# Four broadcast rows move behind the first scores in a four-layer graph network, with new counts of filler products

**Profiler page.** How to read it: one execution, slowest core, us unless ns; L and a number is a source line. 1 busy time by engine, 2 the same in 40 slices (tenths; PEclk the granted TensorE clock), 3 DMA queues, 4 the chain that set the end, 5 groups by cost and what they waited for, 6 DMA issues and landing times.

```text
span 1052.6 us, 24664 instructions
## 1 busy us (share of the span) xinstructions
PE 1026.2 (97%) x8126; PEld 1004.8 (95%) x8126; DVE 738.7 (70%) x3193; ACT 840.3 (80%) x2540; POOL 752.2 (71%) x1011
## 2 busy tenths in 40 slices
PE   7899999999999999999999999999999999999995
PEld 5689999999999999999999999999999999999994
DVE  4786777776777767677776767777676777777643
ACT  2587888888888888888888888888888888888762
POOL 2676778777777777777777777777777777777762
PEclk9899999999999999999999999999999999999998
DMA  6100010011111001111100011110011111000000
GB/s 196 31 21 22 21 31 11 23 31 31 31 32 31 11 22 31 31 32 31 32 8 25 31 32 31 31 31 7 26 31 32 31 31 32 17 15 2 11 12 31
DMA packets 39555, 30.83 MB, mean 29 GB/s; under 512 B 2434, under 2 KB 39426, under 8 KB 39427
## 3 DMA queue, kind: packets, MB, share of 16 engines
q1 hardware_dynamic: 39136, 29.11, 9.3%
q10 hardware_dynamic: 292, 0.15, 0.1%
HBM read 20.86 MB, written 8.39 MB: 28 GB/s over the span
## 4 chain that ended last, share of the span: by engine, by line
PE 94%; DVE 3%; POOL 2%; ACT 1%; issue 1%; ACTq 0%; POOLq 0%; DVEq 0%
PE bank_c L692 28%; PE bank_d L692 24%; PE bank_a L692 20%; PE bank_b L692 7%; PE bank_c L881 3%; PE bank_c L894 2%; PE bank_a L983 1%; PE bank_b L685 1%; PE bank_d L685 1%; PE bank_d L708 1%; PE bank_d L703 1%; PE bank_b L703 1%; PE bank_a L703 1%; PE bank_b L708 1%; PE bank_a L708 1%
## 5 line engine op out<-in xcount | busy, mean ns | idle before, releaser
L496 POOL TENSOR_TENSOR h_l<-h_s,h_h 128x512 fp32r<-128x512 f32 x128 | 163.7, 1290 | 12.6 <-ACT h_h L1267 12.6
L1661 DVE SCALAR_TENSOR_TENSOR h_s<-elu,bank_c 128x512 f32<-128x512 f32 x128 | 87.3, 685 | 71.2 <-POOL elu L517 70.6
L1235 ACT COPY proj<-bank_c 128x344 f32<-128x344 f32 x192 | 86.3, 450 | 63.1 <-PE bank_c L692 61.1
L692 PE MATMUL bank_c<-p_t,proj 128*128 128x128 f32 x1024 | 134.1, 278 | 1.9 <-ACT p_t L1255 1.2
L692 PEld LDWEIGHTS bank_c<-p_t,proj 128*128 128x128 f32 x1024 | 122.2, 191 | 3.9 <-ACT p_t L1255 2.3
L435 POOL TENSOR_TENSOR norm_rstd<-norm_var_eps,half_c 128x2 f32<-128x2 f32 x160 | 110.4, 696 | 8.0
L517 POOL TENSOR_SCALAR elu<-elu 128x512 f32<-128x512 f32 x128 | 78.7, 624 | 43.0 <-ACT elu L1260 42.9
L692 PE MATMUL bank_d<-wo_h,h_h 128*128 128x258 f32 x512 | 104.7, 286 | 0.0
L692 PE MATMUL bank_d<-wo_l,h_h 128*128 128x258 f32 x512 | 102.9, 282 | 0.0
L692 PE MATMUL bank_c<-wh_h,xt_h 128*128 128x344 f32 x384 | 101.6, 345 | 1.0 <-DVE h_s L1661 0.5
L1249 ACT ACTIVATE p<-z,neg_max 128x128 f32<-128x128 f32 x256 | 100.3, 409 | 0.0
(11 more groups left out here) (193 smaller groups left out, 3304.2 us busy)
## 6 DMA issues: line engine op xcount, KB each, us to landing
xt_s<-x_t_in_dram SPq DMA_DIRECT2D x64, 128.0 KB, 2.2
x<-x_in_dram SPq DMA_DIRECT2D x32, 256.0 KB, 3.2
out_dram<-result SPq DMA_DIRECT2D x32, 256.0 KB, 3.3
wh_stage<-wh_in_dram SPq DMA_DIRECT2D x4, 256.0 KB, 4.8
h_s<-wo_in_dram SPq DMA_DIRECT2D x1, 1024.0 KB, 8.7
p<-w_t_in_dram SPq DMA_DIRECT2D x1, 512.0 KB, 7.2
p_t<-ff_in_dram SPq DMA_DIRECT2D x2, 256.0 KB, 6.7
w_s<-w_in_dram SPq DMA_DIRECT2D x1, 256.0 KB, 2.9
```

The lines of the kernel that those rows point to most:

```text
L496: pool.tensor_tensor(h_l[:, h, :, :, :], h_s[:, h, :, :, :], h_h[:, h, :, :, :].bitcast(F32), ALU.subtract).then_inc(h_lo, 1)
L692: last = nc.tensor.matmul(dst, left, right, start=(opens and not adds and k == 0), stop=(closes and k == len(pairs) - 1))
L1235: nc.scalar.copy(proj3[:, b, third * FILL:(third + 1) * FILL], (bank_c1 if k else bank_c0)[:, 0:FILL]).then_inc(head_proj_kept, 1)
L1661: nc.vector.scalar_tensor_tensor(h_s[:, h, :, :, :].rearrange("p c b n -> p (c b n)"), elu3[:, h % 2, :], 0.0, (bank_c0, bank_c1)[h % 2][: ...
```

**Timings so far.**

- median of 3 runs: 1053.7 us (1053.43 to 1053.84)
- profiled execution, its own time: 1054.39 us
- its span: 1052.6 us
- TensorE busy: 1026.2 us, 97%
- ScalarE / GpSimd / VectorE busy: 840.3 (80%) / 752.2 (71%) / 738.7 us (70%)
- chain of waits that ended last: TensorE 94%, VectorE 3%, GpSimd 2%, ScalarE 1%, issue 1%

**Reference program.**

```python
x = layernorm(x + L0(x))   # Wh = x W; softmax(mask(leaky(e_src + e_dst))) @ Wh, slope 0.2
x = layernorm(x + L1(x))   # the same with W to 128 columns; output is concat(attention @ h, h)
x = layernorm(x + L2(x))   # deg * (x Wi^T + b) + adj @ (x Wj^T)
x = layernorm(x + L3(x))   # 4 heads of attention -> elu -> attention over W_out -> elu -> FFN, sum, layernorm, gamma
# in L3, for every head:
Wh = einsum('bnf,hfo->bhno', x, W_heads)
e = leaky(Wh @ a[:, :O] + (Wh @ a[:, O:]).T, 0.01)   # masked by adj, softmax, @ Wh
```

**Patch.** The orders of all five engines' lists are set anew, and the list now starts at another point of the pipeline, so that many steps have their lag one smaller and stand at the other end. In the first units: the rows of heads 0, 1 and 2, which were broadcast in turns 0 and 1, ahead of the first `a_project`, and that of head 3 (turn 3) come in two pairs, one behind the first `a_scores` (turn 2) and one ahead of the first `b_transpose` (turn 3). VectorE's `attend_l1` and `degree_bias` move to turn 0. The spare products, without the 5 at the very start, go from 83 to 70. Every step that computes the result is still emitted once for every unit.

```diff
-LAST_LAG = 9
+LAST_LAG = 11
...
             def turn(u):
-                u.unit(0, 4, spare, 3, bank_c0, HEAD_READ)
...
-                u.unit(0, 4, spare, 2, bank_c0, HEAD_READ)
...
+                u.unit(30, 6, spare, 10, bank_b0)
+                u.unit(31, 6, spare, 13, bank_b0)
...
+                u.at(3, spread_head, 2)
+                u.at(3, spread_head, 3)
+                u.unit(0, 3, spare, 5, bank_b1, L1_READ)
+                u.at(3, b_transpose)
...
+                u.unit(0, 3, spare, 3, bank_b1, L1_READ)
+                u.unit(1, 3, spare, 3, bank_c0, HEAD_READ)
+                u.at(3, b_project)
+                u.unit(31, 5, spare, 3, bank_b0)
...
+                u.unit(0, 2, spare, 1, bank_a1)
+                u.early(2, a_project)
                 u.unit(31, 6, spare, 11, bank_b0)
-                u.unit(30, 6, spare, 8, bank_b0)
...
-                u.unit(0, 3, spare, 15, bank_b1, L1_READ)
-                u.early(3, b_transpose)
...
-                u.at(3, spread_head, 3)
-                u.unit(1, 3, spare, 2, bank_c0, HEAD_READ)
...
-                u.at(1, spread_head, 1)
...
-                u.unit(31, 5, spare, 2, bank_b0)
...
-                u.at(1, spread_head, 2)
...
-                u.unit(31, 6, spare, 10, bank_b0)
...
-                u.unit(0, 2, spare, 6, bank_a1)
-                u.early(2, a_project)
...
+                u.early(2, a_scores)
+                u.at(2, spread_head, 0)
+                u.at(2, spread_head, 1)
...
-                u.unit(30, 6, spare, 2, bank_b0)
-                u.unit(31, 6, spare, 6, bank_b0)
+                u.unit(31, 6, spare, 7, bank_b0)
...
-                u.unit(1, 2, spare, 5, bank_c0, HEAD_READ)
-                u.unit(0, 2, spare, 9, bank_b1, L1_READ)
+                u.unit(0, 2, spare, 4, bank_b1, L1_READ)
+                u.unit(1, 2, spare, 7, bank_c0, HEAD_READ)
                 u.early(2, a_turn)
...
-                u.at(0, spread_head, 0)
-                u.unit(0, 3, spare, 2, bank_c0, HEAD_READ)
...
+                u.unit(0, 3, spare, 3, bank_c0, HEAD_READ)
...
-                u.at(1, attend_l1)
+                u.at(0, attend_l1)
...
-                u.at(2, degree_bias)
+                u.at(0, degree_bias)
```

More of the change, by code:

```diff
@@ L401, in turn @@
             def turn(u):
-                u.late(3, load_next_xt)
-                u.at(0, load_heads)
+                u.at(4, load_out)
+                u.early(8, store)
+                u.at(0, load_l2)
+                u.late(11, store)
+                u.at(4, load_vectors)
+                u.main(8, store)
+                u.at(1, load_heads)
+                u.early(3, load_next_xt)
+                u.late(2, load_next)
+                u.early(3, load_next)
                 u.at(3, load_ff)
-                u.late(8, store)
-                u.early(9, store)
                 u.main(2, load_next_xt)
[L408 to L415, removed]
+                u.main(2, load_next)
+                u.late(1, load_next_xt)
             run_turns(turn)
@@ L577, in turn @@
-                u.late(3, rstd, norm1)
[L578 to L585, removed]
+                u.main(3, variance_eps, norm1)
+                u.main(6, variance_eps, norm3)
+                u.main(3, rstd, norm1)
@@ L586, in turn @@
+                u.at(3, low_ff, 0)
+                u.late(3, rstd, norm1)
                 u.main(6, rstd, norm3)
                 u.late(5, c_head_low, 3)
-                u.early(6, variance_eps, norm3)
+                u.early(6, rstd, norm3)
+                u.main(3, b_low)
+                u.main(2, a_gate)
+                u.late(3, b_bias)
+                u.late(7, shift, norm4)
+                u.main(1, a_low)
                 u.late(3, b_low)
+                u.early(3, b_low)
+                u.early(4, c_bias)
@@ L590, in turn @@
                 u.late(6, variance_eps, norm3)
-                u.early(3, rstd, norm1)
-                u.early(2, a_gate)
-                u.early(6, rstd, norm3)
+                u.late(2, a_gate)
+                u.main(4, c_bias)
                 u.late(6, rstd, norm3)
[L595 to L598, removed]
+                u.early(2, variance_eps, norm0)
+                u.late(4, c_normalise, 0)
@@ L634, in turn @@
[L634 to L645, removed]
+                u.main(4, c_normalise, 0)
@@ new lines, in turn @@
+                u.main(2, rstd, norm0)
+                u.late(5, d_normalise)
+                u.early(5, d_normalise)
+                u.early(4, c_normalise, 0)
+                u.at(4, low_out_columns)
+                u.main(6, variance_eps, norm4)
+                u.main(5, d_normalise)
+                u.early(4, c_normalise, 1)
+                u.at(3, low_out, 0)
+                u.main(6, rstd, norm4)
+                u.main(4, c_normalise, 1)
+                u.late(4, c_normalise, 1)
@@ new lines, in turn @@
+                u.at(2, low_heads, 0)
+                u.late(3, variance_eps, norm2)
+                u.early(1, a_low)
+                u.main(3, variance_eps, norm2)
+                u.late(5, d_elu_less)
+                u.early(3, variance_eps, norm2)
+                u.main(3, rstd, norm2)
+                u.early(5, d_elu_less)
+                u.late(3, rstd, norm2)
+                u.main(5, d_elu_less)
+                u.main(4, c_elu_less, 0)
+                u.late(5, d_output_low)
@@ L646, in turn @@
+                u.late(4, c_elu_less, 0)
+                u.early(3, rstd, norm2)
+                u.main(5, d_output_low)
+                u.early(4, c_elu_less, 0)
+                u.late(6, variance_eps, norm4)
+                u.early(5, d_output_low)
+                u.main(4, c_elu_less, 1)
+                u.late(4, c_elu_less, 1)
+                u.late(6, rstd, norm4)
+                u.late(4, c_head_low, 0)
                 u.early(6, rstd, norm4)
-                u.main(6, rstd, norm4)
@@ L660, in turn @@
-                u.late(4, c_head_low, 1)
[L661 to L665, removed]
+                u.late(4, c_elu_less, 2)
+                u.late(5, d_relu_low)
+                u.early(5, d_relu_low)
+                u.at(3, low_out, 1)
+                u.early(4, c_elu_less, 2)
+                u.early(4, c_elu_less, 3)
@@ new lines, in turn @@
+                u.at(3, low_head_columns)
+                u.main(4, c_elu_less, 2)
+                u.main(5, d_relu_low)
+                u.at(2, low_heads, 1)
+                u.early(4, c_head_low, 0)
+                u.late(4, c_elu_less, 3)
+                u.main(4, c_elu_less, 3)
+                u.at(3, low_ff, 1)
+                u.early(4, c_head_low, 1)
+                u.main(6, shift, norm4)
+                u.late(4, c_head_low, 1)
+                u.main(4, c_head_low, 1)
+                u.early(4, c_head_low, 2)
@@ L667, in _ @@
+                u.early(6, shift, norm4)
+                u.main(4, c_head_low, 2)
+                u.early(2, variance_eps, norm1)
+                u.early(2, rstd, norm1)
+                u.early(1, a_gate)
+                u.early(4, c_head_low, 3)
+                u.at(1, low_l2)
+                u.main(4, c_head_low, 3)
+                u.early(5, variance_eps, norm3)
             pool.memset(ident[:, :], 0.0).then_inc(made, 1)
@@ L1064, in turn @@
-                u.late(6, d_ff1)
+                u.late(6, d_mix)
+                u.early(6, d_turn)
+                u.main(6, d_turn)
+                u.at(3, spread_head, 2)
+                u.at(3, spread_head, 3)
+                u.unit(0, 3, spare, 5, bank_b1, L1_READ)
+                u.at(3, b_transpose)
+                u.at(5, c_turn, 0)
+                u.main(6, d_mix)
+                u.late(5, c_turn, 1)
+                u.early(6, d_mix)
+                u.main(5, c_turn, 1)
+                u.early(5, c_turn, 1)
@@ new lines, in turn @@
+                u.unit(0, 3, spare, 3, bank_b1, L1_READ)
+                u.unit(1, 3, spare, 3, bank_c0, HEAD_READ)
+                u.at(3, b_project)
+                u.unit(31, 5, spare, 3, bank_b0)
+                u.at(5, c_mix, 0)
+                u.late(3, b_scores)
+                u.early(3, b_scores)
+                u.at(5, c_mix, 1)
+                u.main(3, b_scores)
+                u.main(2, a_project)
+                u.unit(0, 2, spare, 1, bank_a1)
+                u.early(2, a_project)
@@ L1065, in turn @@
+                u.unit(31, 6, spare, 11, bank_b0)
+                u.late(6, d_ff1)
+                u.early(6, d_ff1)
+                u.late(2, a_project)
+                u.main(6, d_ff1)
                 u.early(6, d_ff1_low)
-                u.main(6, d_ff1)
                 u.main(6, d_ff1_low)
+                u.early(5, c_mix, 2)
                 u.main(5, c_mix, 2)
+                u.late(6, d_ff1_low)
+                u.late(2, a_scores)
                 u.main(2, a_scores)
-                u.unit(0, 2, spare, 6, bank_a1)
@@ L1102, in turn @@
```

(295 more changed lines are left out.)

362 lines of the change are left out of this document (48 added, 314 removed).

**After the run.** The kernel needs nearly the same time, 0.47% less.

The changed kernel takes 1049.76 us (median of 6 runs, 1047.21 to 1050.87) against 1053.9 us (6 runs, 1053.43 to 1056.29) for the kernel before: ratio 0.9953, 95% interval 0.9938 to 0.9968. The medians lie 4.1 us apart; by the ratio it is 5.0 us (3.4 to 6.5). The profiled execution took 1049.45 us, its span is 1047.7 us against 1052.6, 4.9 us shorter; the profiled execution of the kernel before, 1054.39 us, was 0.5 us above its median. The time lies inside the predicted range. It did not come from where the prediction put it.

A forecast was written before the change was run, and what follows sets the result against it. TensorE was taken to bound the kernel, busy for 300.00 of 300 us in the middle; 3.8 - 0.6 - 0.2 = 3 us from the filling, with perhaps 0.1 at the end, gave 1050.7 us, range 1047.0 to 1054.5.

The forecast's parts named there:

- a new order of the middle units can win nothing and only bring stalls: Middle units: TensorE is busy 300.00 of 300 us at full granted clock, so reordering gains nothing and can only add stalls.
- the first projection starts near 8.4 us, 3.8 us earlier: Start: with head 2's row and all but one spare product gone from ahead, the projection starts 3.8 us earlier than 12.20.
- the slow clock costs the projection 0.6 us and the rows and spares behind the scores 0.2 us: Start: slow TensorE lengthens the first projection some 0.6 us; two rows and 4 spares before the weights' turn cost 0.2 us.
- let the clock stay as it was: After x1's transposes: projection pairs take 0.63 us, 0.43 start to start, at a low clock, which was assumed to stay unchanged.
- its 0.2 us: Between first scores and the turn of the weights: two rows and 4 spares give back 0.2 us of the gain.
- the 3 us: Filling of the pipeline: net gain of 3.8 - 0.6 - 0.2 = 3 us, which every later unit follows.
- the end gains perhaps 0.1 us: End of the kernel: perhaps 0.1 us gained from unchanged work.

The follow-up runs named there:

- the first edit: The kernel before with c_project 4 placed behind b_conv_project 0, not ahead of it, in the middle units: 1051.54 us against 1053.7, ratio 0.9979.

**Why the prediction was right in sum and wrong in place.**

The prediction was 3 us, all from the filling of the pipeline, nothing from the middle and perhaps 0.1 us from the end; it said 1050.7 us, and 1049.76 were measured. That the sum came so near is luck: the filling brought less in the median, and the middle and the end, put at nothing or next to it, brought more.

- **That a new order of the middle units can win nothing and only bring stalls: wrong, and this is the larger part of the result.** The step rested on products that were busy for 300.00 of 300 us at full clock. There was a wait all the same: in each middle unit the fifth head product (`c_project` 4) waited about 0.10 us until ScalarE had copied the one before it out of the same bank. The record of a waiting product follows the last one without a gap and is longer, so neither the busy share nor the list of waits shows it; the weight load that starts with its product and not 0.11 us ahead of it does, and the pair that takes 0.42 us from start to start and not 0.31. With that product moved alone in the old kernel, behind the high part of a convolution's projection, the period fell from 30.73 to 30.64 us and the time by 2.2 us (ratio 0.9979, 0.9969 to 0.9988). Put back alone in the new kernel, the period rose from 30.61 to 30.72 us and the time by 2.1 us. This wait is the main cause of the gain, about half of it (4.1 us by the medians, 5.0 by the ratio).

- The Trainium skill, "Perfetto Trace Analysis", "Identifying the Most-Contended Engine", says that TensorE's matmul busy share is not a good measure of how close one is to the limit, since pipelined instructions look smaller in the trace, and to use the busy share of the weight loads, beside the share of peak arithmetic. The traces agree: from 200 to 500 us the products are busy for 300.00 us in all kernels, and the loads for 298.07 us before, 298.93 after and 298.04 with the product put back. The loads do not rank every pair, though: that last kernel has the lowest of the three and a period of 30.72 us, against 30.73 before.

- **That the first projection starts near 8.4 us, 3.8 us earlier: right.** It started at 8.34 us and not 12.20, and so far the mechanism was as described: one row and the spares had stood ahead of operands that were there at 8 us.

- **That the slow clock costs the projection 0.6 us and the rows and spares behind the scores 0.2 us, so that 3 us are left: this term was mis-sized.** The projection ran about 1 us longer, so the first scores came 2.91 us earlier; at the turn of the first attention weights 0.77 us was left, at x1's transposes 0.25 us. The weights were ready at 14.90 us, and their turn began at 17.93, behind two rows of 3.78 us and 8 spare records of 2.08 us, both at half rate (0.21 us from one spare record to the next, and 0.11 at full rate; the profile prints a granted clock of 1.00 here, so the rate is read from the products); before, the spares held it only from 17.55 to 18.70 us. In another execution with the same start TensorE was at full rate from 11.74 to about 14.7 us: the two rows took 1.98 us and the transposes began at 22.62 us, 2.5 us earlier than before and not 0.25. The prediction let the clock stay as it was, and its 0.2 us is of the right size only where the rows and spares behind the scores run at the higher rate (in that other execution the turn began 0.4 us behind the weights). In the profile of the changed kernel the start won 1.2 us at unit 3, and that only since the stretch at a granted clock of 0.50 (1.2 GHz) ended at 30.1 and not at 33.3 us, so that all but the beginning of unit 1's projection ran at 2.4 GHz.

- The start alone, put into the old kernel, won 1.1 us by the ratio (0.9990, 0.9980 to 0.9999) and 1.7 by the medians, and its fastest execution, the profiled one, was 3.5 us ahead at unit 3. The first scores of unit 3 start at 73.9 to 74.2 us in three profiles with the old start, and at 73.01, 70.98, 70.78 and 70.67 us in four with the new one; the last three are of executions at or near the fastest of their kernels. So the 3 us are there in some executions and not in the typical one. The spread of the changed kernel, 1047.21 to 1050.87 us, is as wide as that. The Trainium skill, "TensorE: Matmul & The Clock Gate", "Part 1: The HAM clock gate", says that the moment at which the clock rises varies from run to run for the same kernel; the traces agree, with the same four products at 3.78 us in one execution and at 1.98 in another.

- **That the end gains perhaps 0.1 us: too small.** Between the output scores of unit 27 and those of unit 29 the new kernel gains 1.3 us (-3.62 to -4.94). The trace shows where: before, the weight loads stood idle for 0.34, 0.38, 0.27 and 0.46 us in front of layer 1's scores and the heads' products between these two places, waiting for ScalarE's copies of layer 1's projection and of the turned weights; none of these waits is left. From the output scores of unit 27 to those of unit 31 four kernels with the old order of the last units take 109.65 to 109.67 us, and three with the new one 108.39 to 108.43. No run moved these steps alone, so which of them does it is read from the trace, not shown by an experiment.

- A second wait was found by the experiments: the 16 products behind the heads' turn waited for ScalarE's second copy of the turned weights. With that copy ahead of an exponential as well, in the old kernel with the first edit, the period fell by another 0.06 us to 30.58. The new kernel has both orders and 30.61 us, so its other new orders cost about 0.03 us a unit.

- The shares: the period fell by 0.12 us in each of 24 middle units, 2.9 us, of which the first wait is 2.2 to 2.4; the start brought 1.1 to 1.7 us and the end 1.3. That is 5.3 to 5.9 us, more than the 4.1 by the medians and near the 5.0 by the ratio (3.4 to 6.5). The share of the start is the least certain.

**What to carry to other kernels.**

Where TensorE is busy for the whole of a stretch, compare the period of one unit with that of a neighbour kernel, and look for weight loads that start together with their product: here that was a wait for a bank, and a small one times all units was more than a large one at the start. Put between two products into the same bank at least the time that the copy out of it needs with its delay (here 0.53 us from the end of one product, at 519.11 us, to the load of the next). Read the waits of the weight loads beside those of the products. A gain in the first 30 us is only as good as the clock at which the moved work then runs, and is to be judged by several executions, not by one profile.

**What the runs showed of the hardware.**

- 1x512 products whose row stands at partition 32 (into bank_b) ran side by side with those at partition 0 (into bank_c) in the kernel before; there 8 records took the time that 4 take alone in the changed kernel, 3.8 us:
```profile
4.19 1.22 PE L722 MATMUL bank_b<-proj,ones 1*128 1x512 f32 x1
4.20 1.22 PE L722 MATMUL bank_c<-proj,ones 1*128 1x512 f32 x1
```
So two of the three rows taken away from the front had cost nothing there, while the two pairs in their new places, all at partition 0, took 3.78 us a pair at half rate and 1.98 at full rate.
- The first fp32r product behind a group of fp32 transposes takes about 0.09 us more for its pair than behind another fp32r product (`c_project` 0.40 against 0.31 us, `b_conv_project` 0.56 against 0.47 for four). Such a change stands 7 times in a middle unit in both kernels, so this did not move the time. That the change of type is the reason, and not something else about these places, was not tested.
